# Every second weight piece: high part in one ScalarE step, low part on VectorE instead of GpSimd

**Trace summary.** The page is one execution under the profiler, slowest core; times in us unless marked ns, Lnnn a source line. Parts: engine busy times, 40 slices in busy tenths (PEclk is TensorE's granted clock), DMA queues, the critical chain, the costliest instruction groups (busy, mean ns, idle before and its releaser), DMA issues.

```text
span 1528.8 us, 35625 instructions
## 1 busy us (share of the span) xinstructions
PE 1470.7 (96%) x14852; PEld 1078.3 (71%) x14852; DVE 1184.6 (77%) x2627; ACT 998.2 (65%) x1422; POOL 997.8 (65%) x511
## 2 busy tenths in 40 slices
PE   6899999999999999999999999999999999999978
PEld 5587777775457788787547887788645787887744
DVE  5888888836888888873788888885588888888255
ACT  5688888865157778875417888877523877777421
POOL 1589999971038998895007889998202899988500
PEclk9999999999999999999999999999999999999989
DMA  8122222212012222122002212221201222220100
GB/s 281 64 60 78 87 88 69 88 38 58 1 37 81 63 74 62 59 65 64 13 1 83 59 59 68 62 84 34 70 1 37 59 63 80 69 69 14 26 1 13
DMA packets 92978, 91.12 MB, mean 60 GB/s; under 512 B 66192, under 2 KB 84080, under 8 KB 92816
## 3 DMA queue, kind: packets, MB, share of 16 engines
q1 hardware_dynamic: 86928, 81.49, 18.1%
q10 hardware_dynamic: 5888, 7.34, 1.6%
HBM read 72.30 MB, written 1.84 MB: 48 GB/s over the span
## 4 chain that ended last, share of the span: by engine, by line
PE 73%; DVE 2%; ACT 1%; issue 1%; DMA 0%; ACTq 0%; DVEq 0%
PE o_ps L1116 23%; PE sc_ps L1093 21%; PE sc_ps L1038 16%; PE a_ps L1073 6%; PE a_ps L1038 3%; PE o_ps L1073 1%; PE a_ps L1077 1%; ACT p_f L566 0%; PE a_ps L1211 0%; PE o_ps L1263 0%; DVE sc_ps L849 0%; PE o_ps L1046 0%; DMA p_f<-in_x 0%; ACT p_hl L561 0%; DVE p_f L992 0%
## 5 line engine op out<-in xcount | busy, mean ns | idle before, releaser
L471 POOL TENSOR_TENSOR p_hl<-p_f,p_hl 125x896 f16<-125x896 f32 x384 | 719.2, 1891 | 367.3 <-ACT p_f L566 367.2
L1116 PEld LDWEIGHTS o_ps<-keys,p_hl 125*128 125x128 f16 x9216 | 532.6, 98 | 74.5 <-POOL p_hl L471 3.1
L1116 PE MATMUL o_ps<-keys,p_hl 125*128 125x129 f16 (+3 forms) x9216 | 563.0, 213 | 2.2 <-POOL p_hl L471 1.9
L1093 PE MATMUL sc_ps<-q_all,keys 128*125 128x448 f16 x2304 | 531.4, 355 | 9.5 <-ACT p_f L566 9.3
L849 DVE SCALAR_TENSOR_TENSOR sc_ps<-sc_ps,mask_c,shift_b 125x896 f32<-125x896 f32 x384 | 444.3, 1157 | 76.3 <-PE sc_ps L1093 65.4
L561 ACT ACTIVATE p_hl<-sc_ps 125x896 f16<-125x896 f32 x384 | 352.1, 917 | 190.7 <-DVE sc_ps L849 185.5
L799 DVE CUSTOM_DVE_ANT_0 xn<-a_ps,mask_b 128x500 f32<-128x500 f32 x609 | 396.2, 672 | 41.7 <-PE a_ps L1073 38.5
L1093 PEld LDWEIGHTS sc_ps<-q_all,keys 128*125 128x125 f16 x2304 | 297.5, 137 | 118.0 <-ACT p_f L566 14.7
L566 ACT ACTIVATE p_f<-sc_ps 125x896 f32<-125x896 f32 x384 | 351.5, 915 | 21.9 <-POOL p_hl L471 21.9
L1073 PE MATMUL a_ps<-keys,q_all 128*128 128x500 f16 x609 | 223.1, 375 | 11.8 <-ACT keys L525 7.4
L695 ACT ACTIVATE p_f<-sc_ps 128x448 f32<-128x448 f32 x56 | 30.4, 543 | 176.0 <-PE sc_ps L1038 176.0
(11 more groups left out here) (133 smaller groups left out, 1216.7 us busy)
## 6 DMA issues: line engine op xcount, KB each, us to landing
ct_f<-in_ctxT SPq DMA_DIRECT2D x32, 750.0 KB, 4.2
c_f<-in_ctx SPq DMA_DIRECT2D x32, 750.0 KB
mask_u<-in_maskT SPq DMA_DIRECT2D x32, 187.5 KB
q_all<-in_wqT SPq DMA_DIRECT2D x4, 512.0 KB, 7.6
w<-in_wo SPq DMA_DIRECT2D x2, 1024.0 KB, 13.8
p_f<-in_x ACTq DMA_DIRECT2D x4, 448.0 KB, 4.4
xg<-in_x ACTq DMA_DIRECT2D x4, 448.0 KB, 3.9
stage<-in_xT ACTq DMA_DIRECT2D x4, 448.0 KB, 4.6
```

What stands on the lines that cost most here:

```text
L471: nc.gpsimd.tensor_tensor(p_hl[0:SP, k % NPB, 1, :], p_f[0:SP, k % 2, :], p_hl[0:SP, k % NPB, 0, :], ALU.subtract).then_inc(p_ready, 1)
L1093: mm = nc.tensor.matmul(sc_ps[k % 2][0:SP, a, 0:HALF], ct[u][kp][:, keys_k], q_all[:, b % GB, qp, a * HALF:(a + 1) * HALF], start=n_pass = ...
L1116: mm = nc.tensor.matmul(o_ps[:, bank, at:at + c1 - c0], p[:, t * 128:(t + 1) * 128], cv[u][0:SP, k, c + c0:c + c1], start=k == 0 and t in ...
```

**Timings so far.**

- median of 3 runs: 1531.15 us (1529.2 to 1532.78)
- the profiled execution: 1530.7 us, span 1528.8 us
- TensorE busy: 1470.7 us (96%)
- VectorE, ScalarE, GpSimd busy: 1184.6, 998.2, 997.8 us
- VectorE's addition of shift and mask, 125x896 (L849): 1157 ns each
- GpSimd's low part of the exponentials, 125x896 (L471): 1891 ns each
- ScalarE's float32 exponential, 125x896 (L566): 915 ns each

**Reference program.**

```python
x = x + tanh(g_xattn) * attention(layernorm(x), ctx, mask, Wq, Wk, Wv, Wo)
h1 = einsum('td,edh->eth', X, W1); h3 = einsum('td,edh->eth', X, W3)      # X = layernorm(x)
y = einsum('eth,ehd->etd', silu(h1) * h3, W2)                             # 8 experts of 176, top 2
out = einsum('etd,te->td', y, gate_full) + (silu(X @ sw1.T) * (X @ sw3.T)) @ sw2.T
x = x + tanh(g_ffn) * out
```

**Patch.** Of each batch's two pieces the first is handled as before. For the second ScalarE makes the high part straight from the raw weights, with the scale in the same operation, after chunk 9, and does nothing after chunk 10. Its low part is made by VectorE in chunk 11, behind that chunk's addition and ahead of the maximum's step, as raw times scale less high part. VectorE's pieces have a semaphore of their own, and each wait for finished pieces becomes two waits for half the number.

```diff
--- before.py
+++ after.py
@@ -218,6 +218,7 @@
         w_scaled = sem("w_scaled")
         w_hi_ready = sem("w_hi_ready")
         w_ready = sem("w_ready")
+        w_ready_dve = sem("w_ready_dve")
         n_made = sem("n_made")
         n_hi_ready = sem("n_hi_ready")
         n_f_ready = sem("n_f_ready")
@@ -376,13 +377,15 @@
 
             def weights_w3():
                 sp.wait_ge(raw_in, 32)
-                sp.wait_ge(w_ready, PARTS_OF_W1)
+                sp.wait_ge(w_ready, PARTS_OF_W1 // 2)
+                sp.wait_ge(w_ready_dve, PARTS_OF_W1 // 2)
                 sp.dma_start(w3_f[1], w3[128:256, :]).then_inc(raw_in, 16)
 
             def weights_w2(a):
                 t0, rows = a * (NH // 2), 7 if a == 0 else 6
                 sp.wait_ge(raw_in, 48 if a == 0 else 64)
-                sp.wait_ge(w_ready, PARTS_OF_STAGE if a == 0 else PARTS_OF_W2A)
+                sp.wait_ge(w_ready, (PARTS_OF_STAGE if a == 0 else PARTS_OF_W2A) // 2)
+                sp.wait_ge(w_ready_dve, (PARTS_OF_STAGE if a == 0 else PARTS_OF_W2A) // 2)
                 if a == 1:
                     sp.wait_ge(tail_zeroed, 1)
                     sp.dma_start(w2_f[0:HLAST, 6, :], w2[(NH - 1) * 128:HID, :]).then_inc(raw_in, 16)
@@ -445,7 +448,7 @@
                         s = nc.gpsimd.memset(w[:, :, HID:], 0.0)
                     s.then_inc(zeroed, 3)
                 n, step = divmod(PART_SLOTS.index((i, k)), 2)
-                if step == 1 and n < N_PARTS:
+                if step == 1 and n % 2 == 0:
                     raw, (hi, lo), _ = parts[n]
                     pool.wait_ge(w_hi_ready, n + 1)
                     nc.gpsimd.tensor_tensor(lo, raw, hi, ALU.subtract).then_inc(w_ready, 1)
@@ -580,16 +583,18 @@
             def weights(i, k):
 
                 n, step = divmod(PART_SLOTS.index((i, k)), 2)
-                if n < N_PARTS:
-                    raw, (hi, lo), loads = parts[n]
-                    if step == 0:
-                        act.wait_ge(raw_in, loads * 16)
-                        if n == 0:
-                            act.wait_ge(n_ready, N_PAIRS)
-                        nc.scalar.activation(raw, raw, ACT.Copy, scale=WS).then_inc(w_scaled, 1)
-                    else:
-                        act.wait_ge(w_scaled, n + 1)
-                        nc.scalar.activation(hi, raw, ACT.Copy).then_inc(w_hi_ready, 1)
+                raw, (hi, lo), loads = parts[n]
+                if step == 0:
+                    act.wait_ge(raw_in, loads * 16)
+                    if n == 0:
+                        act.wait_ge(n_ready, N_PAIRS)
+                if n % 2 == 0 and step == 0:
+                    nc.scalar.activation(raw, raw, ACT.Copy, scale=WS).then_inc(w_scaled, 1)
+                elif n % 2 == 0:
+                    act.wait_ge(w_scaled, n // 2 + 1)
+                    nc.scalar.activation(hi, raw, ACT.Copy).then_inc(w_hi_ready, 1)
+                elif step == 0:
+                    nc.scalar.activation(hi, raw, ACT.Copy, scale=WS).then_inc(w_hi_ready, 1)
 
             def batch(g, i, u, v, first, last):
                 b = g * GB + i
@@ -664,7 +669,8 @@
                 normalise(b_last)
                 split_o(b_last)
                 if g == 0:
-                    act.wait_ge(w_ready, N_PARTS)
+                    act.wait_ge(w_ready, N_PARTS // 2)
+                    act.wait_ge(w_ready_dve, N_PARTS // 2)
                     load_residual(0)
                 if has_next:
                     load_next(g + 1)
@@ -850,6 +856,12 @@
                                                shift_b[0:SP, u, :].rearrange("p (a n) -> p a n", a=2),
                                                ALU.add, ALU.add).then_inc(shifted, 1)
 
+            def low_part(n):
+
+                raw, (hi, lo), _ = parts[n]
+                dve.wait_ge(w_hi_ready, n + 1)
+                nc.vector.scalar_tensor_tensor(lo, raw, WS, hi, ALU.mult, ALU.subtract).then_inc(w_ready_dve, 1)
+
             def take(kind, j, g, i, u, base, n, places):
                 b, turn, a, bank = g * GB + i, base + n, (n - 1) % 2, places[(n - 1) % len(places)]
                 if kind == "seg":
@@ -867,7 +879,8 @@
                 turn, base = 0, turns_before(g, i)
                 for k in range(NC):
                     if (g, i, k) == (0, 6, 2):
-                        dve.wait_ge(w_ready, PARTS_OF_W2A)
+                        dve.wait_ge(w_ready, PARTS_OF_W2A // 2)
+                        dve.wait_ge(w_ready_dve, PARTS_OF_W2A // 2)
                         nc.vector.memset(w2_f[HLAST:128, 6, :], 0.0).then_inc(tail_zeroed, 1)
                     for slot in range(4):
                         if slot == 1:
@@ -876,6 +889,8 @@
                                 row(u, j, base + turn, a_banks[(turn - 1) % 2])
                             if not (first and k == 0):
                                 add_shift(b, k, u, base + len(ROW_SLOTS))
+                            if g == 0 and k == NC - 1 and 0 < i < GB - 1:
+                                low_part(2 * i - 1)
                         if slot == 3 and k == LAG - 2 and not first:
                             normalise(b - 1)
                         for kind, j in plan[k][slot]:
@@ -1204,7 +1219,8 @@
                 pe.wait_ge(xt_ready, ln_own * KD + KD)
                 if g == 0:
                     pe.wait_ge(late_consts_in, 64)
-                    pe.wait_ge(w_ready, N_PARTS)
+                    pe.wait_ge(w_ready, N_PARTS // 2)
+                    pe.wait_ge(w_ready_dve, N_PARTS // 2)
                     pe.wait_ge(zeroed, N_ZERO)
                 for t in range(NT):
                     for k in range(KD):
```

**Forecast.** TensorE was taken as the bound, with 10.7 us open in the six weight-splitting batches. A gain of 1.6 us less 1 us of VectorE delay left about 0.6 us gained: predicted 1530.5 us, range 1526.5 to 1533.5.

**Outcome.** Change in run time: +0.39%.

The changed kernel took 1534.43 us (median of 17 executions, 1532.37 to 1551.54), the kernel before 1531.15 us (median of 17, 1528.68 to 1533.16). Execution by execution the ratio is 1.0039, with a 95% interval of 1.0027 to 1.0052: slower by about 6 us (4 to 8), which is 0.4%. The medians differ by only 3.3 us, since the changed kernel has executions of two lengths: ten took 1532.4 to 1535.5 us and seven 1538.5 us or more, one of them 1551.54 us. The kernel before has no such second length. The profiled execution of the changed kernel is one of the short ones (1532.54 us, span 1530.7 us), so it shows the smaller part of the loss.

A forecast was written before the change was run, and what follows sets the result against it.

The forecast's parts named there:

- GpSimd's low part of the exponentials of chunk 9 sets the length of a batch: Weight-splitting batches: its end at 267.7 us releases ScalarE, whose converted keys release TensorE at 269.82 after 1.48 us idle.
- GpSimd's second piece is not what makes TensorE wait for the keys: Weight-splitting batches: the piece starts at 269.51 us, too late; key splits and first piece cause the 1.48 us stalls.
- what the relief gives: Batch after the last pieces: taking the second pieces off GpSimd and ScalarE gains about 1.6 us, little elsewhere.
- an operation of 1.1 us ahead of the maximum's step is mostly hidden: VectorE: the maximum's copy moves about 0.85 us, hidden by later waits up to about 0.2 us a batch, 1 us altogether.
- the price of the added term: VectorE: six added operations at about 1.1 us each, priced by the 1.16 us of its 896-element addition.
- GpSimd's work ahead of TensorE's wait stays as it is: Weight-splitting batches: the backlog from key splits and first piece stays; falling 1.48 us stalls, up to 8 us, chance a quarter.
- the maximum's step delayed with nothing to hide it: VectorE, six batches: unhidden 0.85 us each makes 5.1 us, less 1.6, so 3.5 us slower; slower given 0.12.

**Why the prediction was wrong.**

**The cause.** The six new VectorE operations read both tensors from SBUF while GpSimd subtracts tensors from SBUF, and the two engines take turns instead of working side by side. The same number of operations and elements, in the same place, but with one of the two tensors taken from PSUM, gave 1529.44 us instead of 1534.43 us, a ratio to the kernel before of 0.9992 (0.9983 to 1.0) instead of 1.0039 (1.0027 to 1.0052). The Trainium skill states it, in SBUF — State Buffer, section Who interferes with whom: "A DVE instruction with two SBUF inputs contends with a GpSimd instruction that reads SBUF". The trace agrees: the operation takes 1.72 to 2.07 us, against 0.94 to 1.06 us with one SBUF tensor, and GpSimd's subtraction behind it up to 2,742 ns for 1,889. And whenever the operation began, it ended 0.93 or 0.94 us (880 elements) or 0.82 us (768) after the end of a GpSimd subtraction.

**How it costs about 3 us in the shorter executions.** The prediction foresaw that GpSimd's low part of the exponentials of chunk 9 sets the length of a batch: its end releases ScalarE, which then converts the next batch's keys, and TensorE waits for these. The new operation waits until GpSimd has done the first weight piece, then holds up the next subtraction, that of chunk 9, by 0.7 to 0.85 us. With that the batch grows by as much, from 35.35 to 36.17 us. From TensorE's last wait of the first batch to its first transposes behind the eight it is 284.3 us before (64.43 to 348.73 us), 288.1 us in the changed kernel (62.90 to 350.99; two more short executions have 287.8 and 288.2) and 283.3 us with the PSUM operand (63.30 to 346.59): 3.8 us lost with the contention, and 1.0 us gained without it, each from single traces. The ten shorter executions of the changed kernel have a median 2.9 us above that of the kernel before. The two profiled ones differ by only 1.8 us, since the one before reached its first batches 1.5 us later, at a granted clock of 0.96 and 0.87 between 20 and 40 us where the changed kernel's had 1.00.

**How it costs more in some.** In 11 of its first 29 executions the changed kernel took 1538.5 us or more. The trace of such a one (1540.4 us) has the VectorE operation at 7.59 us: it got no turn until four GpSimd subtractions in a row were done. TensorE stood 6.54 us for it. One long execution of this kernel was traced. With the same operation moved into the next batch three executions of seven took 1537.5 us or more too, and the trace of one has it at 4.75 us, while no kernel without the two-tensor operation had a long execution. That the other long ones have the same cause is therefore likely, but it isn't shown one by one, the one of 1551.54 us included. What decides whether VectorE gets its turn after one subtraction or after four stayed open: in a short execution and in the long one the operation began equally far, 0.72 us, into GpSimd's.

**What was right.** The prediction said that GpSimd's second piece is not what makes TensorE wait for the keys. With the low parts merely filled with zeros these waits stayed at 1.47 us and the time was 1530.7 us, ratio 0.9999. (The piece did not start behind TensorE's release, as was said, but 0.3 us before it; TensorE's wait did not depend on it.) It put what the relief gives at 1.6 us, in the batch after the last pieces. The place is right and the size too large: the trace with the low parts filled with zeros has 0.8 us there and the one with the PSUM operand 1.0 us. It said that an operation of 1.1 us ahead of the maximum's step is mostly hidden: with the PSUM operand TensorE waits 0.29 us there and 0.2 us less just behind, in three of the batches, and the kernel is not slower.

**The step that failed** is the price of the added term, "adds six operations to VectorE of about 1.1 us, by the 1.16 us of its 896-element addition", and with it the assumption that GpSimd's work ahead of TensorE's wait stays as it is. The addition that served for the price reads its scores from PSUM and one tensor from SBUF; the new operation reads two tensors from SBUF. It took 1.7 to 2.1 us, of which 0.7 to 1.1 us are waiting for GpSimd. GpSimd's own hold, 0.7 to 0.85 us in each of the six batches, was put at nothing, and it is the one that lengthens them. One outcome that the prediction named, the maximum's step delayed with nothing to hide it and 1534.7 us, came near the measured time by luck: the same delay without the contention cost nothing. The predicted 1530.5 us (1526.5 to 1533.5) would have held for the kernel without the contention.

**What to carry to other kernels.**

Before moving elementwise work from GpSimd to VectorE, look where each operand lives and what GpSimd does at that moment: the price must come from a row with the same operand places, beside the same neighbour. An operation whose time doesn't follow its size (here 1.88 us for 768 elements and 1.72 for 880) may be waiting inside, and this trace books that as busy; the test is whether its end keeps a fixed distance from the end of the other engine's operation. When the engine that is held up is the one whose chain sets the stage, even a hold of less than a microsecond goes into the time, here 0.82 us a batch. And a kernel with such a pair should be run often enough to see whether it has a second length.

**What the runs showed of the hardware.**

The turns need not be fair. In the usual case VectorE waited for the one GpSimd operation under way and then held up the next. In the long execution (7.59 us), and at one place of the kernel with the operation moved (4.75 us), it stayed behind through GpSimd operations that followed each other without a gap, and finished 0.93 and 0.83 us after the last. The Trainium skill, SBUF — State Buffer, section SBUF: two separate sides, says that whichever of the two starts first gets the shared pair of ports for its whole instruction and the other fully blocks. The trace agrees that each waits for whole instructions of the other; a wait through several was not expected from it, and the measurement decides.

TensorE's granted clock was 1.00 before the 6.54 us stop and 0.77 in the ten microseconds that begin with its last two, so between its two levels of 1.2 and 2.4 GHz. The waits of 1.0 and 1.44 us in the short executions traced left it at 1.00. A wait of that length is no guarantee, though: in the kernel with zeros it was 0.95 and then 0.88 in the two stretches of ten microseconds around and behind one of 1.47 us.
